# Transposed probabilities of windowed attention: who copies them out of PSUM, three heads to ScalarE and one to VectorE

## The edit

The copy of head 1 moves from VectorE, where it stood between the second and the third maximum, to ScalarE, where it stands behind the first exponential (and behind the copy of the next chunk's x, in slots that have one). VectorE keeps head 3 with the spread sums. The semaphores are counted by engine, three and one per slot, instead of by bank.

```diff
@@ -28,6 +28,7 @@
 DH = D // HEADS
 SCALE = DH ** -0.5
 EPS = 1e-5
+DVE_COPIES, ACT_COPIES = (1, 3)
 KT = D // P
 GROUPS = D // P
 HG = P // DH
@@ -195,8 +196,8 @@
         inv_done = sem("inv_done")
         spread_done = sem("spread_done")
         turned = sem("turned")
-        out_even = sem("out_even")
-        out_odd = sem("out_odd")
+        out_act = sem("out_act")
+        out_dve = sem("out_dve")
         pv_done = sem("pv_done")
         att_done = sem("att_done")
         att_high = sem("att_high")
@@ -586,7 +587,7 @@
                 if h == 0:
                     act.wait_ge(pv_done, count(n - 1))
                 nc.scalar.copy(probs_t[:, parity, h * WIN + keys[0] * P:h * WIN + keys[1] * P],
-                               t_bank[0][:, keys[0] * P:keys[1] * P]).then_inc(out_even, 1)
+                               t_bank[h % 2][:, keys[0] * P:keys[1] * P]).then_inc(out_act, 1)
 
             def exponential(n, parity, h, keys):
                 j = parity * HG + h
@@ -616,6 +617,8 @@
                     exponential(n, parity, 0, keys)
                     if x_in_slot(s, last) is not None:
                         x_split(c, x_in_slot(s, last))
+                    if has_previous:
+                        copy_even(n - 1, 1 - parity, 1, keys_before)
                     exponential(n, parity, 1, keys)
                     if has_previous:
                         copy_even(n - 1, 1 - parity, 2, keys_before)
@@ -625,6 +628,7 @@
             steps(act, step)
             last_slot = BLOCKS * GROUPS - 1
             copy_even(last_slot, last_slot % 2, 0, END)
+            copy_even(last_slot, last_slot % 2, 1, END)
             copy_even(last_slot, last_slot % 2, 2, END)
             att_split(BLOCKS - 1, 1, previous_out(CHUNKS, False, True, 0))
 
@@ -794,12 +798,12 @@
 
             def copy_odd(n, parity, h, keys):
                 dve.wait_ge(turned, n * HG + h + 1)
-                if h == 1:
+                if h == HG - 1:
                     dve.wait_ge(pv_done, count(n - 1))
                 lo, hi = keys[0] * P, keys[1] * P
                 if h == HG - 1:
                     hi = WIN + P
-                nc.vector.tensor_copy(probs_t[:, parity, h * WIN + lo:h * WIN + hi], t_bank[1][:, lo:hi]).then_inc(out_odd, 1)
+                nc.vector.tensor_copy(probs_t[:, parity, h * WIN + lo:h * WIN + hi], t_bank[1][:, lo:hi]).then_inc(out_dve, 1)
 
             def invert(n, parity):
                 dve.wait_ge(exp_done, (n + 1) * HG)
@@ -819,7 +823,7 @@
 
             def normalise(n, parity, g, block_parity):
                 dve.wait_ge(pv_done, n + 1)
-                dve.wait_ge(out_odd, (n + 1) * 2)
+                dve.wait_ge(out_dve, (n + 1) * DVE_COPIES)
                 nc.vector.tensor_tensor(att[:, block_parity, g, :], o_bank[:, g * P:(g + 1) * P],
                                         probs_t[:, parity, HG * WIN:PT_W], ALU.mult).then_inc(att_done, 1)
 
@@ -841,8 +845,6 @@
                         finish(*done, 1 - half, kq_before(c, s - 1))
                     maximum(n, parity, 0, keys)
                     maximum(n, parity, 1, keys)
-                    if has_previous:
-                        copy_odd(n - 1, 1 - parity, 1, keys_before)
                     maximum(n, parity, 2, keys)
                     maximum(n, parity, 3, keys)
                     if x_in_slot(s, last) is not None:
@@ -877,7 +879,6 @@
             last_slot = BLOCKS * GROUPS - 1
             normalise(last_slot - 1, 0, GROUPS - 2, 1)
             invert(last_slot, 1)
-            copy_odd(last_slot, 1, 1, END)
             copy_odd(last_slot, 1, 3, END)
             normalise(last_slot, 1, GROUPS - 1, 1)
             last_unit = UNIT0 + (CHUNKS - 1) * len(FULL) + len(step_units(False, True))
@@ -1072,10 +1073,10 @@
             def turn(n, parity, h, keys):
 
                 pe.wait_ge(exp_done, n * HG + h + 1)
-                if h % 2 == 0:
-                    pe.wait_ge(out_even, n * 2 + h // 2)
+                if h == 1:
+                    pe.wait_ge(out_dve, n)
                 else:
-                    pe.wait_ge(out_odd, n * 2 + h // 2)
+                    pe.wait_ge(out_act, n * ACT_COPIES + (h - 1 if h else 0))
                 for j in range(*keys):
                     last = nc.tensor.transpose(t_bank[h % 2][:, j * P:(j + 1) * P],
                                                probs[:, parity * HG + h, j * P:(j + 1) * P], ident[:, :])
@@ -1088,8 +1089,8 @@
             def attend(n, parity, q, g, half, keys):
 
                 slots, _ = window(q, half, keys)
-                pe.wait_ge(out_even, (n + 1) * 2)
-                pe.wait_ge(out_odd, (n + 1) * 2)
+                pe.wait_ge(out_act, (n + 1) * ACT_COPIES)
+                pe.wait_ge(out_dve, (n + 1) * DVE_COPIES)
                 pe.wait_ge(att_done, n)
                 for j, k in slots:
                     for h in range(HG):
```

## What the kernel has to compute

```python
x = x + attn(layernorm(x))      # q, k, v, o: 512x512 with bias; |i - j| <= 128 allowed
x = x + ternary_ffn(layernorm(x))   # sign(w) * (|w| > 0.5 mean|w|), inputs rounded to -127..127 by their global maximum

# attn
scores = einsum('bhqd,bhkd->bhqk', q, k) * dh ** -0.5 + window_bias
out = einsum('bhqk,bhkd->bhqd', softmax(scores), v)
return out @ wo.T + bo
```

## Where the time went without the edit

| what | us |
|---|---|
| time, median of 3 (lowest to highest) | 1666.87 (1666.32 to 1667.99) |
| the profiled execution: its own time, its span | 1670.37, 1668.4 |
| busy in the span: TensorE, VectorE, ScalarE, GpSimd | 1615.7, 1329.6, 1086.6, 290.2 |
| TensorE busy in 360 to 660 us, in 960 to 1260 us (300 us each) | 299.00, 298.82 |
| VectorE, ScalarE busy in 360 to 660 us | 241.06, 196.68 |
| TensorE busy in 1520 to 1540 us, in 1540 to 1560 us (20 us each; last chunk) | 15.73, 14.08 |
| all copies of transposed probabilities: VectorE (L802), ScalarE (L588), 512 each | 312.2, 238.7 |

### One profiled run, no edit

One profiled execution on the slowest core, in us unless ns is written; L12 is line 12 of the kernel. 1 busy time (PEld: TensorE's weight loads), 2 busy tenths in 40 slices (PEclk: granted clock), 3 DMA queues, 4 the chain that ended last, 5 costly groups with the idle time before them and its releaser, 6 DMA issues.

```text
span 1668.4 us, 44998 instructions
## 1 busy us (share of the span) xinstructions
PE 1615.7 (97%) x16440; PEld 1242.8 (74%) x16451; DVE 1329.6 (80%) x4042; ACT 1086.6 (65%) x2945; POOL 290.2 (17%) x476
## 2 busy tenths in 40 slices
PE   7999999999999999999999999999999999987598
PEld 6777787777777788777777778777777777765354
DVE  7688888878788878878787887888788887778587
ACT  3566666666666666666666666666666666666387
POOL 3121121112211111112211111211212111111100
PEclk9999999999999999999999999999999999999799
DMA  5000101010100101010010101011010101011298
GB/s 177 26 28 27 52 15 52 27 51 15 52 27 27 39 28 52 27 39 27 27 52 24 42 27 52 15 38 41 27 52 14 52 27 39 27 39 52 83 376 331
DMA packets 47960, 92.81 MB, mean 56 GB/s; under 512 B 3840, under 2 KB 3840, under 8 KB 47744
## 3 DMA queue, kind: packets, MB, share of 16 engines
q1 hardware_dynamic: 47744, 89.93, 15.7%
HBM read 56.37 MB, written 33.55 MB: 54 GB/s over the span
## 4 chain that ended last, share of the span: by engine, by line
PE 95%; DVE 2%; issue 1%; ACT 1%; DMA 0%; POOL 0%; SPq 0%; POOLq 0%; DVEq 0%; ACTq 0%
PE bank L1080 20%; PE bank L979 15%; PE bank L981 14%; PE bank L980 14%; PE bank L1097 12%; PE bank L1065 11%; PE bank L1180 4%; PE bank L1000 2%; PE bank L1084 2%; PE bank L1170 1%; PE bank L1177 1%; DVE keys_lo L691 1%; ACT probs L595 0%; ACT probs_t L588 0%; DVE probs_t L802 0%
## 5 line engine op out<-in xcount | busy, mean ns | idle before, releaser
L595 ACT ACTIVATE probs<-probs,neg_max 128x384 f32<-128x384 f32 (+1 forms) x1024 | 610.0, 599 | 15.5 <-DVE neg_max L816 14.0
L816 DVE CUSTOM_DVE_ANT_0 probs<-bank,mask 128x384 f32<-128x384 f32 (+1 forms) x1024 | 509.6, 535 | 59.5 <-PE bank L1065 56.5
L588 ACT COPY probs_t<-bank 128x384 f32<-128x384 f32 (+1 forms) x512 | 238.7, 466 | 426.9 <-PE bank L1080 426.4
L1080 PE MATMUL bank<-ident,probs 128*128 128x128 f32 x2944 | 422.9, 278 | 8.1 <-DVE probs_t L802 4.3
L1080 PEld LDWEIGHTS bank<-ident,probs 128*128 128x128 f32 x2944 | 332.9, 141 | 100.9 <-issue 54.5
L802 DVE COPY probs_t<-bank 128x384 f32<-128x384 f32 (+2 forms) x512 | 312.2, 610 | 68.8 <-PE bank L1084 65.7
L514 POOL COPY spread<-inv_sum 128x128 f32<-128x128 f32 x256 | 75.1, 293 | 1152.8 <-DVE inv_sum L806 1138.0
L1097 PE MATMUL bank<-probs_t,v 128*32 128x128 f32 x5888 | 214.1, 277 | 10.8 <-ACT probs_t L588 7.8
L1097 PEld LDWEIGHTS bank<-probs_t,v 128*32 128x32 f32 x5888 | 145.5, 109 | 101.0 <-issue 88.7
L595 ACT ACTIVATION_READ_ACCUMULATOR probs<-probs,neg_max 128x1 f32 x1024 | 194.6, 190 | 0.0
L823 DVE TENSOR_TENSOR att<-bank,probs_t 128x128 f32<-128x128 f32 x256 | 74.4, 290 | 95.9 <-PE bank L1097 89.5
(11 more groups left out here) (119 smaller groups left out, 2592.6 us busy)
## 6 DMA issues: line engine op xcount, KB each, us to landing
x_res<-in_L_attn_x_dram SPq DMA_DIRECT2D x64, 256.0 KB, 2.7
out_dram<-x_res SPq DMA_DIRECT2D x64, 256.0 KB, 2.1
out_dram<-v SPq DMA_DIRECT2D x32, 512.0 KB, 7.3
x_in<-in_L_attn_x_dram SPq DMA_DIRECT2D x15, 1024.0 KB, 5.5
x_early<-out_dram SPq DMA_DIRECT2D x12, 512.0 KB, 6.3
probs<-out_dram SPq DMA_DIRECT2D x12, 512.0 KB, 6.2
x_in<-out_dram SPq DMA_DIRECT2D x8, 512.0 KB, 6.3
x_in<-in_L_attn_x_dram SPq DMA_DIRECT2D x4, 256.0 KB, 3.7
```

Source lines behind the costliest of these rows:

```text
L588: nc.scalar.copy(probs_t[:, parity, h * WIN + keys[0] * P:h * WIN + keys[1] * P], t_bank[0][:, keys[0] * P:keys[1] * P]).then_inc(out_even, 1)
L595: nc.scalar.activation(probs[:, j, cols], probs[:, j, cols], ACT.Exp, bias=neg_max[:, j:j + 1], scale=-1.0, accum_out=row_sum[:, j:j + 1]) ...
L816: nc.vector.tensor_tensor_reduce(out=probs[:, j, cols], in0=scores[h][:, cols], in1=mask[:, cols], scale=-SCALE, scalar=FAR, op0=ALU.add, ...
L1080: last = nc.tensor.transpose(t_bank[h % 2][:, j * P:(j + 1) * P], probs[:, parity * HG + h, j * P:(j + 1) * P], ident[:, :])
```

## On the chip

The kernel needs nearly the same time, 0.28% more.

The change took 1672.03 us (median of 9, 1670.89 to 1672.96) against 1667.48 us for the kernel before: a ratio of 1.0028, 95% interval 1.0017 to 1.0038. It is slower by 4.6 us, outside the range that was predicted and on the other side.

The account below looks back on a forecast made before the run. TensorE was taken as the limit in the fifteen full chunks, with waits to shorten in the last. Gains of 2.5 us at unit starts and 3 us in the last chunk made 1666.9 - 5.5 = 1661.4 us, range 1656 to 1668.

Parts of the forecast that it names:

- TensorE limits the full chunks, and ScalarE takes the third copy in its idle time there.: Fifteen full chunks: TensorE busy 299 of 300 us; ScalarE's new 0.48 us copy fits almost wholly into idle time, without new waits.
- A lighter VectorE wins back 2.5 of the 3.8 us that TensorE waits for it at the starts of units, since it reaches the end of a slot up to 0.47 us earlier.: Unit starts in full chunks: TensorE waits 2.7 + 1.1 = 3.8 us for VectorE; about 2.5 us of it was counted on.
- In the last chunk VectorE's last copy releases `attend`, not ScalarE's.: Last chunk, slots without a unit: the wait before `attend` ends at 1545.66, just behind VectorE's last copy, ending at 1545.55.
- So taking 0.55 us out of VectorE's row brings that copy forward by 0.3 us a slot, 3 us in all.: Ten last-chunk slots without a unit: 0.42 to 0.55 us less VectorE work gains about 0.3 us each, 3 us.
- the 0.25 us: Slot with a unit: ScalarE's copy of head 1 would end near 858.4, 0.25 us later than VectorE's ended (858.15).
- less where head 3's transposes must wait for ScalarE: Last-chunk slots without a unit: an unsized allowance against the average gain of about 0.3 us a slot.
- The other side, with ScalarE's row setting the slots without a unit, at 1674.6 us.: Slower case: 0.37 us in ten slots without a unit, 0.1 us in 40 full slots, 7.7 us; slower had chance 0.11.

## Afterwards

### Why the prediction was wrong

The main cause of the 4.6 us: the copy of head 1 was put on ScalarE behind the first exponential, and in the ten slots of the last chunk that have no unit (no projection or output matmuls) TensorE waits for it before it can transpose head 3. At full clock that makes such a slot 0.19 to 0.20 us longer (4.97 to 5.16 us), 1.7 us over the nine of them among slots 3 to 14, counted from 0. In these slots TensorE's granted clock also fell to 0.50 four times instead of once, which cost another 3.9 us in the profiled executions; behind slot 14 the change was then 1.5 us quicker (115.6 us to the end, 117.1 before). With only that copy moved ahead of the exponential, and the split left at three and one, the kernel took 1663.73 us, 4.4 us less than the kernel before it (ratio 0.9971, 0.9960 to 0.9982).

- *TensorE limits the full chunks, and ScalarE takes the third copy in its idle time there.* Right. Full slots take 5.86 to 5.87 us before and after, and with two and two put back in the last chunk alone the time was that of the kernel before (ratio 1.0001, 0.9992 to 1.0010).
- *A lighter VectorE wins back 2.5 of the 3.8 us that TensorE waits for it at the starts of units, since it reaches the end of a slot up to 0.47 us earlier.* Wrong: those waits went from 2.7 + 1.1 to 2.4 + 1.1 us, 0.3 us. In the slots ahead of them VectorE's copy of head 3 was already waiting for TensorE's transposes before the change, 0.32 us at ten of the 13 places, and now waits 0.79 us there: the 0.47 us went into that wait, and what VectorE does behind the copy starts no earlier. The waits of the kernel before show it: this copy waited for the transposes in 217 of 256 slots, 65.7 us in all.
- *In the last chunk VectorE's last copy releases `attend`, not ScalarE's.* Right: `attend` starts 0.10 us behind the end of that copy in both kernels, while ScalarE's had long ended.
- *So taking 0.55 us out of VectorE's row brings that copy forward by 0.3 us a slot, 3 us in all.* This is the step that failed and gave the result its sign. VectorE's copy has two predecessors, the last maximum and the transposes of head 3 with the spread. In these slots the maxima came last. The change shortened their side by 0.55 us and lengthened the other: the copy of head 1 now ends 2.76 us after the slot's first score matmul, not 2.51, and VectorE's copy starts 0.19 us later behind 0.57 us of idle time. The prediction had the 0.25 us, read from a slot with a unit, where six matmuls stand between the transposes of heads 1 and 2 and hide it; for slots where nothing stands between them it allowed that the gain is "less where head 3's transposes must wait for ScalarE", but not that the slot gets longer. With the copy ahead of the exponential, both sides were short and the slot fell to 4.59 us, 0.38 us below before: the gain that was forecast for these slots was there, behind the wrong order.
- *The clock was not in the sum.* In the profiled executions slots 3 to 14 took 63.75 us before and 69.32 us after, 5.57 us apart. With useless matmuls in TensorE's waits the granted clock stayed at 1.00 in both kernels and the same slots took 62.62 and 64.32 us, 1.70 us apart; the difference, 3.87 us, is the clock's. The executions without a trace agree: their mean granted clock was 0.991 in seven of nine with the change, and 0.993 or 0.994 in 25 of 29 without it. In the medians less went with the useless matmuls: 4.6 us apart without them, 2.8 and 3.0 us with them, so 1.6 to 1.8 us. Of the rest, 1.7 us is the row of waits. The other 1 us or so lies, as far as the traces tell, in the clock behind the last of these matmuls: with somewhat more of them, the stretch from the last slot to the ternary layer took 26.7 us before and 27.7 us with the change, whose last output unit ran at 0.50 throughout. Why the change loses clock there too stays open.
- *The other side, with ScalarE's row setting the slots without a unit, at 1674.6 us.* It had the right engine and stretch, but sized the term at 0.37 us a slot (0.19 us measured), counted waits in full slots that never came, and again left out the clock.

The Trainium skill, page "TensorE: Matmul & The Clock Gate", section "Architectural detail: the array is 16× 32×32, not 1× 128×128", has it that ScalarE and VectorE take their instructions strictly in order. The trace of the kernel after agrees: in a slot without a unit TensorE had transposed head 1 by 1518.26 us, and the copy began at 1518.96, as soon as ScalarE was through with the exponential ahead of it (1518.35 to 1518.97).

### What to carry to other kernels

When work is moved from a busy engine to an idle one, its place in the new engine's order can decide more than either load, as it did here: put it where its data are ready, ahead of longer work that nobody waits for. Trace both predecessors of the instruction that releases the next stage, not just the one that comes last now; shortening one helps only as far as the other. A small idle time ahead of that instruction in the kernel before, here 0.32 us, says that the other side is already the later one. And read each kind of slot by itself: slack found in a slot with filler work says nothing about one without, even when those are ten of 256.

### What the runs showed of the hardware

TensorE's clock also fell without a long wait. The first fall in the last chunk, at 1500 us before and 1498 us after, came behind a wait of 1.9 and 2.1 us. Ahead of the three others of the change (1504, 1538 and 1548 us) no wait was over 0.83 us. Ahead of the one at 1538 us TensorE's waits were 0.33, 0.46 and 0.83 us; the kernel before, with 0.33, 0.21 and 0.88 us in the same slot, kept 1.00. The lengths of the waits alone do not decide it: slots 7 to 9 of the change had the same three waits, 0.33, 0.46 and 0.83 us, and kept 1.00. Which slot falls stays open. Useless matmuls in these waits kept the clock at 1.00 in slots 3 to 14 at no cost to the slots (4.97 and 5.16 us with and without), and made the kernel before itself 1.6 us faster (ratio 0.9986, 0.9977 to 0.9995). The clock rows show 1.00 and 0.50, the levels of 2.4 and 1.2 GHz.

The Trainium skill, page "TensorE: Matmul & The Clock Gate", section "A second HAM failure mode: psum-queue depth-cycling", describes another kernel whose clock goes back and forth because TensorE pauses briefly and often between groups of matmuls. The three falls behind short waits agree with that; slots 7 to 9, with the same short waits and no fall, show that it does not always come to it.
